# A gated graph cell: aggregation, row sums and biases in one phase of TensorE on two groups of 64 rows

### What does this kernel compute?

```python
def _gnn_cell(A, hidden, w_in, b_in, w_out, b_out, w_ih, w_hh, b_ih, b_hh, b_iah, b_oah):
    n = A.shape[1]
    input_in = jnp.matmul(A[:, :, :n], hidden @ w_in.T + b_in) + b_iah
    input_out = jnp.matmul(A[:, :, n:], hidden @ w_out.T + b_out) + b_oah
    inputs = jnp.concatenate([input_in, input_out], axis=2)
    gi = inputs @ w_ih.T + b_ih
    gh = hidden @ w_hh.T + b_hh
    i_r, i_i, i_n = jnp.split(gi, 3, axis=2)
    h_r, h_i, h_n = jnp.split(gh, 3, axis=2)
    resetgate = jax.nn.sigmoid(i_r + h_r)
    inputgate = jax.nn.sigmoid(i_i + h_i)
    newgate = jnp.tanh(i_n + resetgate * h_n)
    return newgate + inputgate * (hidden - newgate)
# B, N, H, V = 512, 50, 128, 12500; A is (512, 50, 100); hidden = emb[items], one step, all float32
```

### What does the change do?

- A^T is no longer placed in a block-diagonal tile. One ScalarE copy (128 partitions x 400) writes it to AT, and a second one (128 x 200) writes rs_bd with its rows as they come; the zeroed tiles go away.
- The aggregation of a chunk is 8 matmuls, each with a contraction over 64 rows (one sample) and 100 columns, in place of 4 over 128 rows and 200 columns; the two halves s write to different banks of ps_u.
- The product with v_rows is likewise split by s into matmuls over 64 rows and 200 columns, six for the three gates; three stand ahead of the aggregation and three behind it. The reset gate is thus finished behind the aggregation of the next chunk, and ahead of the phase TensorE waits for the cell's earlier sigmoid and sum.
- The gate biases enter as rows of ones in A_nat and rows of b_rows, and no longer as the bias of ScalarE's activations. The order of tokens within a chunk changes from (Q s q i) to (s Q q i), undone in the addition that writes o_sb.

```diff
+            load_column(bhn_sb[:, 0:1], b_hh[2 * H:3 * H])
+            sp.wait_ge(rows_zeroed, 1)
+            sp.dma_start(bg_rows[0:1, :], b_ih.rearrange("(o k) -> o k", o=1)).then_inc(biases_in, 16)
+            sp.dma_start(bg_rows[1:2, 0:2 * H], b_hh[0:2 * H].rearrange("(o k) -> o k", o=1)).then_inc(biases_in, 16)
...
-        A_bd = sb("A_bd", [128, 2, 2, 2, P2])
-        rs_bd = pair("rs_bd", [128, 2, 2, P2], fp32r)
+        AT = sb("AT", [128, 2, CT // 2])
+        rs_bd = pair("rs_bd", [128, CT // 2], fp32r)
...
                 act.wait_ge(AT_done, c + 1)
                 if not (number(c) and c < 1):
                     act.wait_ge(agg_done, c)
+                act.activation(AT[:, :, :], ps_x[:, 0:CT].rearrange("p (d t) -> p d t", d=2), ACT.Copy)\
+                   .then_inc(A_placed, 1)
                 if not (number(c) and c < 2):
                     act.wait_ge(z_done, c - 1)
-                x = ps_x[:, 0:2 * 2 * P2].rearrange("p (Q d t) -> p Q d t", Q=2, d=2)
-                for s in range(2):
-                    lo = s * HALF
-                    act.activation(A_bd[lo:lo + HALF, :, s, :, :], x[lo:lo + HALF, :, :, :], ACT.Copy)
-                    last = act.activation(rs_bd[par][lo + 32:lo + HALF, :, s, :], x[lo + 32:lo + HALF, :, 0, :], ACT.Copy)
-                last.then_inc(A_placed, 1)
+                act.activation(rs_bd[par][:, :], ps_x[:, 0:CT // 2], ACT.Copy).then_inc(rs_placed, 1)
             def copy_h(c, par):
                 act.wait_ge(hT_done, c + 1)
                 if not (number(c) and c < 2):
                     act.wait_ge(d_made, c - 1)
-                src = ps_h[:, :].rearrange("p (Q q s i) -> p Q q s i", Q=2, q=2, s=2)
-                dst = hT[par][:, :].rearrange("p (Q s q i) -> p Q q s i", Q=2, s=2, q=2)
-                for Q in range(2):
-                    last = act.activation(dst[:, Q], src[:, Q, :, :, 0:N], ACT.Copy)
-                last.then_inc(hT_copied, 1)
+                src = ps_h[:, :].rearrange("p (g s i) -> p g s i", g=CTILES, s=2)[:, :, :, 0:N]
+                dst = hT[par][:, :].rearrange("p (s g i) -> p g s i", s=2, g=CTILES)
+                act.activation(dst, src, ACT.Copy).then_inc(hT_copied, 1)
...
-                act.activation(r_sb[par][:, :], ps_r[:, 0:CT], ACT.Sigmoid, bias=gate_bias[:, 0:1]).then_inc(r_made, 1)
+                act.activation(r_sb[par][:, :], ps_r[:, 0:CT], ACT.Sigmoid).then_inc(r_made, 1)
...
+            dve.wait_ge(A_zeroed, 1)
+            for par in range(2):
+                last = dve.memset(A_nat[par][:, 0, :, ONES:ONES + 2], 1.0)
+            last.then_inc(A_zeroed, 1)
+            dve.wait_ge(ones_step, 1)
+            dve.memset(ones_rows[:, :].rearrange("p (s j) -> p s j", s=2)[:, :, ONES:ONES + 2], 1.0).then_inc(ones_step, 1)
...
                 dve.wait_ge(A_loaded[par], 32 * (k + 1))
-                dve.tensor_reduce(out=rs[par][0:P2, :, :],
+                dve.tensor_reduce(out=rs[par][0:P2, :, :].rearrange("p g d -> p d g"),
                                   in_=A_nat[par][0:P2, :, :, 0:N],
                                   axis=AX.X, op=ALU.add).then_inc(rs_summed, 1)
                 dve.wait_ge(rs_summed, c + 1)
-                slots = A_nat[par][0:P2, 0, :, N:N + 2 * RS].rearrange("p g (d x) -> p d g x", d=2)
-                dve.tensor_copy(slots[:, :, :, 0:2].bitcast(fp32r),
-                                rs[par][0:P2, :, :].unsqueeze(3).to_broadcast([P2, 2, CTILES, 2]))\
+                slots = A_nat[par][0:P2, 0, :, N:N + 2 * RS].rearrange("p g (x d) -> p g x d", d=2)
+                dve.tensor_copy(slots[:, :, 0:2, :].bitcast(fp32r),
+                                rs[par][0:P2, :, :].unsqueeze(2).to_broadcast([P2, CTILES, 2, 2]))\
                    .then_inc(rs_hi_put, 1)
                 dve.wait_ge(rs_hi_put, c + 1)
-                dve.tensor_tensor(slots[:, :, :, 2], rs[par][0:P2, :, :], slots[:, :, :, 0], ALU.subtract)\
+                dve.tensor_tensor(slots[:, :, 2, :], rs[par][0:P2, :, :], slots[:, :, 0, :], ALU.subtract)\
                    .then_inc(rs_put, 1)
...
-            dve.memset(A_bd[:], 0.0)
-            for t in rs_bd:
-                last = dve.memset(t[:].bitcast(fp32), 0.0)
-            last.then_inc(bd_zeroed, 1)
             dve.wait_ge(rows_zeroed, 1)
-            dve.wait_ge(biases_in, 96)
-            for half in range(2):
-                for d in range(2):
-                    at = half * HALF + N + d * RS
-                    last = dve.tensor_copy(b_rows[:, d, at:at + RS], b_sb[:, d:d + 1].to_broadcast([128, RS]))
+            dve.wait_ge(biases_in, 112)
+            for d in range(2):
+                rows = b_rows[:, d, :].rearrange("p (s j) -> p s j", s=2)
+                sums = rows[:, :, N:N + 2 * RS].rearrange("p s (x d) -> p s x d", d=2)[:, :, :, d]
+                dve.tensor_copy(sums, b_sb[:, d:d + 1].unsqueeze(2).to_broadcast([128, 2, RS]))
+                last = dve.tensor_copy(rows[:, :, ONES:ONES + 2], b_sb[:, 2 + d:3 + d].unsqueeze(2).to_broadcast([128, 2, 2]))
...
-                dve.tensor_tensor(o_sb[:, par * CT:par * CT + CT], e_sb[par][:, :], n_sb[par][:, :], ALU.add)\
-                   .then_inc(o_made, 1)
+                o = o_sb[:, par * CT:par * CT + CT].rearrange("p (Q s t) -> p s Q t", Q=2, s=2)
+                e = e_sb[par][:, :].rearrange("p (s Q t) -> p s Q t", Q=2, s=2)
+                n = n_sb[par][:, :].rearrange("p (s Q t) -> p s Q t", Q=2, s=2)
+                dve.tensor_tensor(o, e, n, ALU.add).then_inc(o_made, 1)
...
                 pe.wait_ge(b_rows_made, 1)
                 for d in range(2):
-                    pe.matmul(ps_in[:, 0:G * H], b_rows[:, d, :], w_ihT[:, d, :], start=d == 0, stop=d == 1)
-            def constants():
-                for g in range(G):
-                    for d in range(2):
-                        last = pe.matmul(ps_in[:, BANK - G + g:BANK - G + g + 1], w_ihT[:, d, g * H:g * H + H],
-                                         b_sb[:, 2 + d:3 + d], start=d == 0, stop=d == 1)
-                last.then_inc(constants_done, 1)
...
-                    pe.wait_ge(A_placed, c)
+                    pe.wait_ge(rs_placed, c)
                 for Q in range(2):
                     for d in range(2):
-                        at = (2 * Q + d) * P2
+                        at = (2 * d + Q) * P2
...
                 pe.wait_ge(A_placed, c + 1)
                 if not (number(c) and c < 1):
                     pe.wait_ge(u_lo_made, c)
-                for Q in range(2):
-                    u = ps_u[:, Q, 0:CT].rearrange("p (d s q i) -> p s d q i", d=2, s=2, q=2)
-                    for q in range(2):
-                        last = pe.matmul(u[:, :, :, q, :], h_nat[j][:, 2 * Q + q, :],
-                                         A_bd[:, Q, :, :, q * N:q * N + N], start=True, stop=True)
+                for g in range(CTILES):
+                    for s in range(2):
+                        rows = slice(s * HALF, s * HALF + HALF)
+                        u = ps_u[:, s, 0:CT].rearrange("p (d g i) -> p d g i", d=2, g=CTILES)
+                        last = pe.matmul(u[:, :, g, :], h_nat[j][rows, g, :], AT[rows, :, g * N:g * N + N],
+                                         start=True, stop=True)
                 last.then_inc(agg_done, 1)
-            def gate(psum, g, par, terms):
+            def gate(psum, g, terms, first=True, ends=True):
                 at = slice(g * H, g * H + H)
                 products = []
                 for w, hi, lo in terms:
                     products += [(C_hi[:, w, at], hi), (C_lo[:, w, at], hi), (C_hi[:, w, at], lo)]
-                if terms[0][0] == 0:
-                    products.append((v_rows[:, at], rs_bd[par][:, :, :, :].rearrange("p Q s t -> p (Q s t)")))
                 for n, (w, x) in enumerate(products):
-                    last = pe.matmul(psum[:, 0:CT], w, x, start=n == 0, stop=n == len(products) - 1)
+                    last = pe.matmul(psum[:, 0:CT], w, x, start=first and n == 0, stop=ends and n == len(products) - 1,
+                                     skip_group_check=True)
                 return last
+            def add_rows(par, psum, g, s, start, stop):
+                rows = slice(s * HALF, s * HALF + HALF)
+                return pe.matmul(psum[:, s * CT // 2:s * CT // 2 + CT // 2], v_rows[rows, g * H:g * H + H],
+                                 rs_bd[par][rows, :], start=start, stop=stop, skip_group_check=True)
...
-                gate(ps_hn, 2, par, of_h).then_inc(hn_done, 1)
+                gate(ps_hn, 2, of_h).then_inc(hn_done, 1)
                 if number(c) and c < 1:
                     pe.wait_ge(setup_done, 1)
                 pe.wait_ge(u_lo_made, c + 1)
                 if not (number(c) and c < 1):
                     pe.wait_ge(r_made, c)
-                gate(ps_r, 0, par, of_u + of_h).then_inc(r_done, 1)
+                gate(ps_r, 0, of_u + of_h, ends=False)
```

(117 more changed lines are left out.)

### Where does the old version spend its time?

The page is one execution under the profiler, slowest core; times in us unless marked ns, Lnnn a source line. Parts: engine busy times, 40 slices in busy tenths (PEclk is TensorE's granted clock), DMA queues, the critical chain, the costliest instruction groups (busy, mean ns, idle before and its releaser), DMA issues.

```text
span 510.6 us, 10116 instructions
## 1 busy us (share of the span) xinstructions
PE 494.0 (97%) x2975; PEld 488.6 (96%) x2975; DVE 392.5 (77%) x761; ACT 309.3 (61%) x648; POOL 272.4 (53%) x271
## 2 busy tenths in 40 slices
PE   4899999999999999999999999999999999999994
PEld 3799999999999999999999999999999999999993
DVE  4677878877777887787887787887787887778774
ACT  3465566566566566566566566556656656656651
POOL 6777655556556555556556555545555555655000
PEclk9999999999999999999999999999999999999998
DMA  5225554334554333545433444333445433444222
GB/s 116 52 52 97 91 90 69 69 61 80 83 88 75 70 63 67 88 85 76 74 64 68 84 83 87 70 66 62 81 81 88 73 68 64 75 83 86 47 34 32
DMA packets 167742, 37.50 MB, mean 73 GB/s; under 512 B 162480, under 2 KB 163632, under 8 KB 167728
## 3 DMA queue, kind: packets, MB, share of 16 engines
q1 hardware_dynamic: 158448, 23.47, 28.2%
q0 software_dynamic: 8192, 13.15, 13.5%
q10 hardware_dynamic: 1088, 0.72, 0.5%
HBM read 27.85 MB, written 13.11 MB: 80 GB/s over the span
## 4 chain that ended last, share of the span: by engine, by line
PE 95%; issue 2%; DMA 1%; DVE 1%; POOL 1%; ACT 0%; POOLq 0%; DVEq 0%
PE ps_z L587 23%; PE ps_r L587 23%; PE ps_u L574 17%; PE ps_in L587 16%; PE ps_hn L587 7%; PE ps_h L562 5%; PE ps_x L549 4%; DMA h_nat<-in_L_rec_emb_dram,idx_all 1%; DMA items_sb<-in_r_items_dram 1%; POOL h_nat L269 1%; DVE oT L503 0%; PE ps_h L514 0%; ACT z_sb L358 0%; DVE e_sb L491 0%; DVE o_sb L497 0%
## 5 line engine op out<-in xcount | busy, mean ns | idle before, releaser
L269 POOL DMA_INDIRECT h_nat<-in_L_rec_emb_dram,idx_all x256 | 269.0, 1051 | 196.3 <-PE ps_u L574 121.3
L353 ACT ACTIVATE n_sb<-p_sb,gate_bias 128x400 f32<-128x400 f32 x64 | 40.4, 632 | 98.6 <-DVE p_sb L485 98.6
L574 PE MATMUL ps_u<-A_bd,h_nat 128*128 128x200 f32 x512 | 97.0, 332 | 0.0
L574 PEld LDWEIGHTS ps_u<-A_bd,h_nat 128*128 128x128 f32 x512 | 88.4, 189 | 0.0
L322 ACT ACTIVATE u_hi<-ps_u 128x800 fp32r<-128x800 f32 x64 | 53.7, 840 | 47.5 <-PE ps_u L574 47.5
L488 DVE TENSOR_TENSOR d_sb<-hT,n_sb 128x400 f32<-128x400 f32 x64 | 36.8, 576 | 44.7 <-ACT n_sb L353 44.7
L450 DVE TENSOR_TENSOR u_lo<-ps_u,u_hi 128x800 fp32r<-128x800 f32 x64 | 63.3, 989 | 3.7 <-ACT u_hi L322 1.5
L300 ACT ACTIVATE A_bd<-ps_x 64x400 f32<-64x400 f32 x128 | 63.0, 492 | 2.8 <-DVE gate_bias L467 2.1
L346 ACT ACTIVATE r_sb<-ps_r,gate_bias 128x400 f32<-128x400 f32 x64 | 38.0, 594 | 25.3 <-PE ps_r L587 25.2
L587 PE MATMUL ps_in<-u_hi,C_hi 128*128 128x400 f32 x128 | 53.0, 414 | 0.0
L491 DVE TENSOR_TENSOR e_sb<-d_sb,z_sb 128x400 f32<-128x400 f32 x64 | 37.0, 578 | 12.7 <-ACT z_sb L358 12.6
(11 more groups left out here) (99 smaller groups left out, 1065.5 us busy)
## 6 DMA issues: line engine op xcount, KB each, us to landing
out_dram<-oT SPq DMA_DIRECT2D x128, 100.0 KB, 2.6
A_nat<-in_r_A_dram SPq DMA_DIRECT2D x128, 78.1 KB
h_nat<-in_L_rec_emb_dram,idx_all POOLq DMA_INDIRECT x256, 3.3
w_ih_sb<-in_L_rec_w_ih_dram ACTq DMA_DIRECT2D x1, 384.0 KB, 3.7
w_hh_sb<-in_L_rec_w_hh_dram ACTq DMA_DIRECT2D x1, 192.0 KB, 4.9
items_sb<-in_r_items_dram SPq DMA_DIRECT2D x1, 100.0 KB, 2.8
w_in_sb<-in_L_rec_w_in_dram ACTq DMA_DIRECT2D x1, 64.0 KB, 3.6
w_out_sb<-in_L_rec_w_out_dram ACTq DMA_DIRECT2D x1, 64.0 KB, 3.8
```

Of the source, the lines that this page charges most:

```text
L269: pool.indirect_dma_start(out=h_nat[j][:, t, :], out_offset=None, in_=emb, in_offset=bass.IndirectOffsetOnAxis(ap=idx_all[:, at:at + 1], a ...
L353: act.activation(n_sb[par][:, :], p_sb[par][:, :], ACT.Tanh, bias=gate_bias[:, 2:3]).then_inc(n_made, 1)
L574: last = pe.matmul(u[:, :, :, q, :], h_nat[j][:, 2 * Q + q, :], A_bd[:, Q, :, :, q * N:q * N + N], start=True, stop=True)
```

### What were the times without the change?

| what | value |
|---|---|
| time, median of 3 runs | 513.61 us |
| profiled execution's own time | 512.51 us |
| its span | 510.6 us |
| granted TensorE clock, mean | 0.996 of full speed |
| PE busy | 494.0 us (97%) |
| DVE busy | 392.5 us (77%) |
| ACT busy | 309.3 us (61%) |
| POOL busy | 272.4 us (53%) |
| chain that ended last | PE 95%, issue 2%, DMA 1%, DVE 1%, POOL 1% |
| of the chain: ps_z, ps_r, ps_u, ps_in, ps_hn | 23%, 23%, 17%, 16%, 7% |

### What happened to the run time?

The kernel now needs 3.5% less time.

The changed kernel takes 495.71 us (494.79 to 496.19) against 513.55 us before (medians of 4 runs): a ratio of 0.9654, 95% interval 0.9633 to 0.9676, or 17.8 us less. The forecast was 483 us in a range of 466 to 512 us, so the time fell on the predicted side and in the range, but the gain is little more than half of the 31 us that were expected.

The account below looks back on a forecast made before the run. TensorE was taken to bind, with VectorE next: a chunk falls from 7.6 to about 7.1 us, 0.5 us x 64 = 32 us less, 482 us; with setup changes of about 1 us, 483 us, range 466 to 512 us.

Parts of the forecast that it names:

- TensorE binds, and the phase is where the time comes from: Across the chunks TensorE is busy 97% of the span; aggregation and row-sum products cost 1.9 us of a 7.6 us chunk.
- The two groups of 64 rows run side by side: In aggregation and row products, two 64-row groups overlap, each carrying half the streamed columns: 0.68 + 0.27 = 0.95 us.
- The phase will cost 0.95 us, perhaps 1.1 us: Aggregation plus row-sum products on TensorE fall from 1.9 us a chunk to 0.95 us, perhaps 1.1 us.
- The passage between full and half rows: On TensorE around the half-row phase, changing between full and half rows raises 0.95 us to perhaps 1.1 us a chunk.
- VectorE will then bind at 7.08 us a chunk: VectorE is next to bind: 6.61 us a chunk plus a 0.94 us output transpose every second chunk, mean 7.08 us.
- its own figures for TensorE alone, 6.8 us a chunk: With the shorter phase, TensorE's own stream would need about 6.8 us a chunk, in place of 7.6 us.
- ScalarE's shorter work lets VectorE's cast of hT start at once: ScalarE drops an A_bd and an rs_bd copy; hT comes about 0.8 us earlier, so VectorE's 0.82 us idle can vanish.
- The other side, 532 us, if nothing overlaps: In the phase, 22 passes of about 0.1 us replace 1.9 us by 2.2 us: 532 us; chance of slower 0.10.
- The setup about 1 us: Before the chunks, the setup changes were put at about 1 us.

### Why the prediction had the direction right and the gain too large

**TensorE binds, and the phase is where the time comes from: right.** Before and after, TensorE has 95 to 96% of the chain of waits, and once the chunks run no engine makes it wait. The phase of aggregation and row products went from 1.90 to 1.61 us, and a chunk from 7.60 to 7.30 us.

**The two groups of 64 rows run side by side: right, and it is the main cause of the gain.** With the same eight matmuls issued group by group, so that neighbours share a row group, the kernel took 536.1 us in place of 495.7 us: the overlap is worth 40 us, and without it the change would cost 4.3% over the 513.6 us of before. The page TensorEngine Tiling (Array Packing) of the Trainium skill, section Key Properties, says that different tiles can load and multiply in parallel; the trace agrees, with two products starting at 250.56 us, and with the weight loads of the two groups starting in pairs.

**The phase will cost 0.95 us, perhaps 1.1 us: this is the step that failed.** It costs 1.61 us. The prediction halved the streamed columns and stopped there. Two terms were left out or made too small:

- The pace of weight loads. The phase has 22 products, 11 in each row group, and each needs its own load of 128 weight columns. The groups load side by side, but within a group there is only one load every 0.11 us: 11 x 0.11 = 1.21 us, more than the 0.95 us of streaming. Before, a pass of 200 columns (0.17 us) hid its load; by half of that, a half-row pass streams for only about 0.085 us, less than its load takes. Streaming 50 columns per pass in place of 100 changed nothing (495.2 us), and cutting the weights to 72 columns on top of that brought 18.8 us (476.4 us). This term is 0.26 us a chunk.
- The passage between full and half rows. 1.61 less 1.21 leaves 0.40 us, which the trace after shows as 0.10 us going in (0.28 us from the last full product to the first half ones, in place of 0.18 us), 0.09 us at the first pair (0.20 us to the next one, in place of 0.11 us), and about 0.2 us coming out (0.49 us from the last half product to the second full one, in place of 0.11 and 0.18 us). The forecast had 0.15 us for it. One more passage in each chunk, with the same instructions, cost 31 us, 0.49 us a chunk, a lost partner included. The page TensorEngine Tiling (Array Packing) of the Trainium skill, section Key Properties, also names a drain when the tiling mode changes, which the gaps here agree with.

**VectorE will then bind at 7.08 us a chunk: a floor is there, but it was not reached.** With six full products of the update gate left out the chunk took 6.97 us (a single run) and TensorE waited for VectorE. The prediction limited the gain by this floor, 0.5 us a chunk; in truth TensorE stopped falling at 7.30 us. The forecast of 483 us came as near as it did only because this floor, which played no part, stood in for most of the cost that the phase was missing: by its own figures for TensorE alone, 6.8 us a chunk, the prediction would have been off by another 0.3 us a chunk.

**ScalarE's shorter work lets VectorE's cast of hT start at once: right, but no gain can be seen in it.** VectorE's 0.82 us wait for hT is gone, and VectorE waits up to 1.02 us for the reset gate in its place, while TensorE waits for neither engine in the chunks, before or after. No run put ScalarE's longer copies beside the new phase, so whether 7.30 us could be kept with them is not shown.

**The other side, 532 us, if nothing overlaps:** the run with the groups in turn came to 536 us and its phase to about 2.25 us, where this path had 2.2 us. Its pass was put at 0.1 us and is 0.11 us within one group; some overlap was left where one group follows the other, so the nearness of the two totals is in part luck.

**The setup about 1 us: too small.** In the profiled executions the second chunk begins 2.0 us later than before (29.3 against 27.3 us). 1.35 us of it is a granted clock of 0.50 of full speed, 1.2 GHz, over nine products, right behind a wait of 1.3 us for v_rows in which TensorE stood idle.

### What carries over to other kernels?

When a matmul is split over row groups, take for each group the longer of its streaming and its weight loads, one load per product, and add the passage into and out of the half-row phase. The groups run side by side in both, but halving what a product streams does not shorten its load. Here splitting pays only while neighbours in the program lie in different row groups, and while the phase is kept in one piece; both were worth more (40 and 31 us) than the whole gain of the change. And before counting on a lighter engine, see whether the bound one waits for it at all.

### What did the hardware show unexpectedly?

- Within one row group, products that each load 128 weight columns start every 0.11 us with 1 (full rows), 50 or 100 columns streamed, and two groups of 64 rows do so side by side; with 72 weight columns and 50 streamed it is 0.07 us.
- A full-row product alone between two half-row stretches holds TensorE 0.38 us, against 0.18 us in a row of its like.
- With the aggregation issued group by group, some of it still overlapped: 16 passes took 1.32 us on the chain, and not the 1.8 us that 0.11 us for each would give.
